# Everything behind the first attention run as one interleaved program over 512-token chunks

**Trace summary.** How to read it: one execution, slowest core, us unless ns; L and a number is a source line. 1 busy time by engine, 2 the same in 40 slices (tenths; PEclk the granted TensorE clock), 3 DMA queues, 4 the chain that set the end, 5 groups by cost and what they waited for, 6 DMA issues and landing times. The chain is left out here.

```text
span 2935.8 us, 35309 instructions; the slowest of 8 cores (2905.1 to 2935.8 us)
## 1 busy us (share of the span) xinstructions
PE 2337.9 (80%) x11156; PEld 1001.6 (34%) x11156; DVE 1114.3 (38%) x2056; ACT 1223.2 (42%) x1734; POOL 166.4 (6%) x271
## 2 busy tenths in 40 slices
PE   4888887878883769999985976666666849999996
PEld 1222222222221324444432633334333314444442
DVE  3444445445553330000022255555555343413420
ACT  1467655667782133113122145565555431111110
POOL 1010111111111000000000000000000000010000
PEclk8899988889887889999997965555555879999998
DMA  8133434534346032332212010000000045575527
GB/s 101 51 105 98 133 101 140 123 105 125 113 142 211 10 72 86 72 72 72 54 33 43 1 30 1 1 1 1 1 1 1 1 63 74 87 83 61 87 22 157
DMA packets 209425, 200.90 MB, mean 68 GB/s; under 512 B 130592, under 2 KB 177696, under 8 KB 208736
## 3 DMA queue, kind: packets, MB, share of 16 engines
q0 software_dynamic: 107328, 139.48, 23.4%
q1 hardware_dynamic: 101920, 59.16, 7.9%
HBM read 228.76 MB, written 25.43 MB: 87 GB/s over the span
## 5 line engine op out<-in xcount | busy, mean ns | idle before, releaser
L642 ACT ACTIVATE P<-S,NEGC 128x1024 bf16<-128x1024 f32 x512 | 551.4, 1122 | 234.7 <-PE S L510 208.3
L527 PE MATMUL G<-P,V 128*128 128x512 bf16 x1024 | 334.5, 411 | 5.8 <-DVE TU L682 4.8
L510 PE MATMUL S<-QP,KP 64*128 64x512 bf16 x1024 | 214.7, 414 | 35.4 <-ACT P L642 27.0
L1032 PE MATMUL PH<-XLNA,W1S 128*128 128x512 bf16 x1024 | 223.5, 382 | 15.2 <-DMA W1S<-w1b 14.1
L1046 PE MATMUL PH<-HSB,W2S 128*128 128x512 bf16 x1024 | 221.3, 379 | 2.1 <-ACT HSB L1057 2.1
L1495 PE MATMUL PGU<-XLN,WGS 128*128 128x512 bf16 x768 | 183.1, 382 | 26.4 <-DMA WUS<-wu 26.4
L1280 PE MATMUL PZB<-Z,ONES_B 1*64 1x256 bf16 x128 | 49.6, 387 | 174.8 <-DVE Y L1419 174.8
L1076 DVE TENSOR_TENSOR X<-X,TF 128x512 f32<-128x512 f32 x32 | 22.1, 692 | 434.1 <-ACT TF L1066 434.1
L1501 PE MATMUL PGU<-XLN,WUS 128*128 128x512 bf16 x768 | 182.7, 381 | 0.0
L1528 ACT ACTIVATE SGT<-PGU 128x512 bf16<-128x512 f32 x96 | 57.3, 597 | 269.7 <-PE PGU L1495 269.7
L1515 PE MATMUL PDN<-HH,WDS 128*128 128x512 bf16 x768 | 166.2, 379 | 2.9 <-DVE HH L1548 2.3
(11 more groups left out here) (208 smaller groups left out, 3263.3 us busy)
## 6 DMA issues: line engine op xcount, KB each, us to landing
WSL<-w POOLq DMA_DIRECT2D x128, 512.0 KB, 4.7
W1S<-w1b SPq DMA_DIRECT2D x16, 1024.0 KB, 5.2
W2S<-w2b SPq DMA_DIRECT2D x16, 1024.0 KB, 6.6
WGS<-wg POOLq DMA_DIRECT2D x12, 1024.0 KB, 9.6
WUS<-wu POOLq DMA_DIRECT2D x12, 1024.0 KB, 13.9
WDS<-wd POOLq DMA_DIRECT2D x16, 768.0 KB, 8.2
RB<-rden SPq DMA_DIRECT2D x64, 128.0 KB, 4.3
w1b<-WTB POOLq DMA_DIRECT2D x32, 256.0 KB, 4.0
```

Of the source, the lines that this page charges most:

```text
L510: m = e.matmul(S[:, (i % 2) * 1024 + aa * 512: (i % 2) * 1024 + aa * 512 + 512], KP[pr % 2][64 * aa:64 * aa + 64, kt * 128:(kt + 1) * 128] ...
L527: m = e.matmul(G[b % 2][:, aa * 512:(aa + 1) * 512], V0[:, v0:v0 + 128], P[i % 4][:, aa * 512:(aa + 1) * 512], start=(kt == 0), stop=(kt = ...
L642: e.activation(P[i % 4][:, :], S[:, (i % 2) * 1024:(i % 2) * 1024 + 1024], AF.Exp, bias=NEGC[pr % 2][:, 0:1]).then_inc(s_exp, 1)
L1032: i = e.matmul(PH1[:, (g % 4) * 512:(g % 4) * 512 + 512], W1S[fb % 2][:, c * 512 + fi * 128: c * 512 + fi * 128 + 128], XLN[:, x0: x0 + 51 ...
```

**Timings so far.**

| quantity | value |
|---|---|
| median of 3 executions | 2946.01 us (2942.69 to 2946.5) |
| profiled execution, span of the slowest core | 2935.8 us |
| spans of the eight cores | 2905.1 to 2935.8 us |
| TensorE matmul busy | 2337.9 us (80%), 11156 instructions |
| ScalarE busy | 1223.2 us (42%) |
| VectorE busy | 1114.3 us (38%) |
| moved by DMA | 200.90 MB |

**Reference program.**

```python
# layer 0: 16-head softmax attention, then a GELU network with ternary weights
x = x + L0_attn(layernorm(x), Wqkv, bqkv, Wo, bo)          # d_model 1024
h = gelu(layernorm(x) @ ternary(W1).T + b1)                # 1024 -> 4096
x = x + h @ ternary(W2).T + b2                             # 4096 -> 1024
# layer 1: 16-head causal attention with a feature map, q and k of 16 features
qf, kf = taylor_exp(q), taylor_exp(k)      # [1, q/d^(1/4), q q^T/(sqrt(2) sqrt(d))]
A = tril(qf @ kf.T);  y = A @ v
z = 1 / (qf . cumsum(kf) + EPS)
x = x + (y * z) @ Wo
# then a gated network, weights int32 times 1/127
h = silu(layernorm(x) @ w_gate.T) * (layernorm(x) @ w_up.T)  # 1024 -> 3072
x = x + h @ w_down.T                                         # 3072 -> 1024
```

**Modification.** The first attention keeps its form. Its output projection and everything behind it become one block, in which every engine walks through its part of one list of work items (`SEQ`) that is made when the program is built. The item names: `W0` and `W1` output projections, `F0a`/`F0b` the two products of the GELU network, `QK`/`V` the projections of the second attention, `G`/`U`/`F1b` those of the gated network, `ST`/`LE`/`AP` layernorm statistics and their use, `S`/`P` scores and values of the second attention, `XL`/`XS` load and store of a residual piece (128 features x 512 tokens).

- Work goes by chunks of 512 tokens; matmul items of different stages, and the steps of the second attention, are interleaved.
- The feature map is not built any more: (q.k + 4)^2 + 16 is 32 times the same polynomial of the score, squared by ScalarE (`Square`, bias 4) with 16 added by VectorE, over all causal key blocks, with no running state and no transposes. Numerator and denominator carry the same factor.
- The residual lives in DRAM (`xr`) and passes through a ring of six SBUF pieces; the last pieces go straight to `out`.
- All weights of these stages are bfloat16 in DRAM. While the first attention runs, GpSimd issues 27 converting DRAM to DRAM transfers (7 of `wsf`, 12 of the gate and up weights, 8 of the down weights). Behind it, GpSimd issues the weight slabs (128 x 4096 bfloat16; 128 x 3072 for `F1b`) into a ring of five, each once for every chunk; the sync engine issues residual pieces and the small transfers of the denominators.
- Matmul results of the dense items go through two PSUM buffers of 128x512.

```diff
+    dram["xr"] = nc.dram_tensor("xr", [3, NT, 8, 128, 512], F32, kind="Internal").ap()
...
+            def cast_weights(k):
+                if k < 7:
+                    e.dma_start(dram["wsb"][k], dram["wsf"][k]).then_inc(d_pc, 16)
+                elif k < 13:
+                    e.dma_start(dram["wgb"][k - 7], dram["wg1"][k - 7]).then_inc(d_pc, 16)
+                elif k < 19:
+                    e.dma_start(dram["wub"][k - 13], dram["wu1"][k - 13]).then_inc(d_pc, 16)
+                elif k < 27:
+                    e.dma_start(dram["wdb"][k - 19], dram["wd1"][k - 19]).then_inc(d_pc, 16)
...
+                if n % 4 == 1:
+                    cast_weights(n // 4)
...
-            for g in range(NFC * NT):
-                tc, fc = divmod(g, NFC)
-                if fc == 0:
-                    e.wait_ge(s_nrm, NB - NT + tc + 1)
-                if g >= 4:
-                    e.wait_ge(o_ev, g - 3)
-                elif g == 0:
-                    e.wait_ge(s_exp, NSTEP)
-                for c in range(NFC):
-                    m = e.matmul(S[:, (g % 4) * 512:(g % 4) * 512 + 512],
-                                 WO0[:, c * 1024 + fc * 128: c * 1024 + fc * 128 + 128],
-                                 Y[:, c * T + tc * 512: c * T + tc * 512 + 512],
-                                 start=(c == 0), stop=(c == NFC - 1))
-                m.then_inc(o_mm, 1)
...
-                if b == NB - 1:
-                    for tc in range(NT):
-                        e.dma_start(
-                            X.rearrange("p (c t) -> p c t", c=NFC)[:, :, tc * 512:(tc + 1) * 512],
-                            dram["x"].rearrange("p (c t) -> p c t", c=NFC)[
-                                :, :, tc * 512:(tc + 1) * 512]).then_inc(d_xr[tc], 16)
...
+    NXP, NWR, NAB, NYU, NQM = 6, 5, 4, 4, 3
...
+        def follow(tok):
+            kind = tok[0]
+            if kind == "XS" and tok[1] + NXP < 4 * NB:
+                later(2, ("XL", tok[1] + NXP))
+            elif kind == "ST":
+                later(1, ("LE", tok[1]))
+                for j in range(4):
+                    later(2 + j // 2, ("AP", tok[1], j))
+            elif kind == "P" and STEPS[tok[1]][2]:
+                w = STEPS[tok[1]][0]
+                later(0, ("E", w))
+                if w % 2 == 1:
+                    p = w // 2
+                    later(1, ("DN", p))
+                    later(3, ("DL", p))
+                    later(5, ("RC", p))
+                    later(5, ("DS", p))
+                    later(7, ("RB", p))
+                    later(9, ("NM", p))
...
+        def step():
+            u = state["u"]
+            w = STEPS[u][0]
+            if FIRST[w] == u:
+                if w % 16 == 0:
+                    seq.append(("QM", w))
+                if w % 16 < 15:
+                    later(0, ("QM", w + 1))
+            seq.append(("S", u))
+            later(2, ("P", u))
+            state["u"] += 1
+        def unit(tok, last):
+            state["acc"] += state["rate"] if state["u"] < state["open"] else 0.0
+            while state["acc"] >= 1.0:
+                state["acc"] -= 1.0
+                if state["u"] < state["open"]:
+                    step()
+            seq.append(tok)
+            tick[0] += 1
+            if last and tok[0] in ("W0", "F0b", "W1", "F1b"):
+                if tok[0] != "F1b":
+                    later(1, ("C", state["ln"], tok[2], state["m"]))
+                later(2, ("XS", state["m"]))
+                state["m"] += 1
+                if tok[0] != "F1b" and tok[2] == 7:
+                    later(3, ("ST", state["ln"], tok[1]))
+                    state["ln"] += 1
...
+        def attention(t, rate):
+            state["open"] = FIRST[16 * t + 15] + len(steps_of(t))
+            state["rate"] = rate
+        for m in range(NXP):
+            seq.append(("XL", m))
+        for kind, c in (("W0", 0), ("W0", 1), ("W0", 2), ("F0a", 0), ("F0b", 0), ("F0a", 1),
+                        ("F0b", 1), ("QKV", 0)):
+            stage(kind, c)
+        attention(0, 0.45)
+        for kind, c in (("F0a", 2), ("W0", 3), ("QKV", 1), ("F0b", 2)):
+            stage(kind, c)
+        attention(1, 0.85)
+        stage("F0a", 3, (8, "W1", 0))
+        stage("QKV", 2)
+        stage("F0b", 3)
+        attention(2, 1.1)
+        stage("F1a", 0, (8, "W1", 1))
+        stage("QKV", 3)
+        stage("F1b", 0)
+        attention(3, 1.2)
+        stage("F1a", 1, (16, "W1", 2))
+        for kind, c in (("F1b", 1), ("F1a", 2), ("W1", 3), ("F1b", 2), ("F1a", 3), ("F1b", 3)):
+            stage(kind, c)
+        while due:
+            tick[0] += 1
+            flush()
+        return seq
...
+        def tail_pe(e):
+            def slab_of(tok):
+                n = SLAB[tok]
+                e.wait_ge(d_wr[n % NWR], 16 * (n // NWR + 1))
+                return WR[n % NWR]
+            def eight(tok, xln, fi):
+                g = GROUP[tok]
+                if g >= 2:
+                    e.wait_ge(ev[g % 2], g // 2)
+                W = slab_of(tok)
+                for c in range(NFC):
+                    i = e.matmul(PD[g % 2][:, :], W[:, c * 512 + fi * 128: c * 512 + fi * 128 + 128],
+                                 xln[:, c * 512: c * 512 + 512], start=(c == 0), stop=(c == NFC - 1))
+                i.then_inc(mm, 1)
+            for tok in SEQ:
+                kind = tok[0]
+                if kind == "W0":
+                    c, fc = tok[1:]
+                    eight(tok, Y0[:, c * 4160: c * 4160 + 4096], fc % 4)
...
+                elif kind == "S":
+                    u = tok[1]
+                    w, segs, _ = STEPS[u]
+                    t, h = divmod(w, 16)
+                    if FIRST[w] == u:
+                        if h == 0:
+                            evicted(e, [GROUP["QK", t, 2], GROUP["QK", t, 3]])
+                        e.wait_ge(a_qm, w + 1)
+                    if u >= 2:
+                        e.wait_ge(a_q, u - 1)
+                    for kt, q0, nq, col in segs:
+                        i = e.matmul(PS[u % 2][:, col:col + nq],
+                                     KF[:, (h // 8) * T + kt * 128: (h // 8) * T + kt * 128 + 128],
+                                     QM[w % NQM][:, q0:q0 + nq], start=True, stop=True)
+                    i.then_inc(a_s, 1)
+                elif kind == "P":
+                    u = tok[1]
+                    w, segs, last = STEPS[u]
+                    t, h = divmod(w, 16)
+                    if FIRST[w] == u:
+                        if h == 0:
+                            evicted(e, [GROUP["V", t, hf, t4] for hf in range(2) for t4 in range(4)])
+                            e.wait_ge(v_one, t + 1)
+                        if w >= 2:
+                            e.wait_ge(a_e, w - 1)
+                    e.wait_ge(a_m, u + 1)
+                    for s, (kt, q0, nq, col) in enumerate(segs):
+                        i = e.matmul(PY[w % 2][:, q0:q0 + nq], V1[:, kt * 1040 + h * 65: kt * 1040 + h * 65 + 65],
+                                     AB[u % NAB][:, col:col + nq], start=(FIRST[w] == u and s == 0),
+                                     stop=(last and s == 1))
+                    i.then_inc(a_p, 1)
...
+        def tail_act(e):
+            for tok in SEQ:
+                kind = tok[0]
+                if kind == "F0a":
+                    c, f = tok[1:]
+                    g = GROUP[tok]
+                    e.wait_ge(mm, g + 1)
+                    e.activation(HB[:, f * 512: f * 512 + 512], PD[g % 2][:, :], AF.Gelu,
+                                 bias=B1[:, f:f + 1]).then_inc(ev[g % 2], 1)
...
+                elif kind == "C":
+                    n, d, m = tok[1:]
+                    key = M_OF[m]
+                    g = GROUP[key if key[0] in ("W0", "W1") else (*key, 3)]
+                    if d == 0:
+                        if n >= 3:
+                            e.wait_ge(mm, USER[n - 3])
+                        if n >= 1:
+                            e.wait_ge(mm, GROUP[LNORM[n - 1]] + 2)
+                    e.wait_ge(ev[g % 2], g // 2 + 1)
+                    e.activation(XLN[n % 3][:, d * 512: d * 512 + 512], XP[m % NXP][:, :], AF.Copy)
+                    e.activation(SQ[:, d * 512: d * 512 + 512], XP[m % NXP][:, :], AF.Square).then_inc(x_c, 1)
...
+                elif kind == "S":
+                    u = tok[1]
+                    _, segs, _ = STEPS[u]
+                    size = segs[1][3] + segs[1][2]
+                    e.wait_ge(a_s, u + 1)
+                    if u >= NAB:
+                        e.wait_ge(a_p, u - NAB + 1)
+                    e.activation(AB[u % NAB][:, 0:size], PS[u % 2][:, 0:size], AF.Square,
+                                 bias=CB[:, 1:2]).then_inc(a_q, 1)
...
+                if kind in ("W0", "F0b", "W1", "F1b"):
+                    c, d = tok[1:3]
+                    if kind in ("F0b", "F1b") and tok[3] != (3 if kind == "F0b" else 2):
+                        continue
```

(219 more changed lines are left out.)

978 lines of the change are left out of this document (255 added, 723 removed).

**Outcome.** Faster: a run takes 11.8% less time than it did.

| | before | after |
|---|---|---|
| median | 2946.26 us | 2606.15 us (three of four executions 2579.08 to 2606.45) |
| ratio | 1 | 0.8825, 95% interval 0.8775 to 0.8876 |
| span of the profiled execution | 2935.8 us | 2604.3 us |
| last matmul of the first attention | 906.7 us | 1064.1 us |
| from there to the end | 2029 us | 1540 us |

In some executions the cores of one die run slower than the others whatever the kernel; the ratios leave those out, the medians move by at most about 2 us with them, and of the experiment with the second attention on its own only one execution, 2807.6 us, is left, and of its profile the rows of core 1, which was among the undisturbed ones, 2785.0 us.

What follows compares the result with a forecast made beforehand. TensorE was taken to bound the part behind the first attention, needing about 1425 us near full clock. 906 + 10 + 25 + 1425 + 35 + 115 + 10 = 2526 us of span; predicted 2510 us, 8 in 10 between 2410 and 2650 us.

Steps and rivals of the forecast that it cites:

- TensorE's work behind the first attention would be 1425 us near full clock: Behind the first attention: 5440 dense matmuls of 512 columns, about 1187 us, plus 237 us for the causal attention's columns.
- The 27 conversions go under the first attention and may add 10 us: In the first attention: converting transfers, 50 MB read, run beneath it, its slabs coming three ahead; may add 10 us.
- 25 us from the end of the attention to the first new matmul: At the joint behind the first attention: last denominators, block change and a first slab of 5.2 us take 25 us.
- 35 us in the projections: Output projections: 30 to 40 us, each wanting 2 MB of slabs and 4 MB of residual pieces in 14 us.
- 115 us for evictions, layernorms and clock: Behind the first attention: 8% of matmul time for evictions through two PSUM buffers, layernorm chains and clock below full.
- 10 us for the end: At the kernel's tail: 10 us added to the span.
- conversions and clock slightly better than that: Whole kernel: with these slightly better than the 2526 us sum assumes, about 2510 us is the likeliest.
- The strongest way to the other side: Behind the first attention: sync queue and PSUM stalls keep clock 0.50, 3790 us, or 3080 us if half; slower given 0.03.

**Why the prediction was right, and where two of its terms were not.**

The prediction was 2510 us, within 2410 to 2650 us; the kernel takes 2606 us, 340 us less than before. The direction and the range hold.

**The main cause of the gain** is that everything behind the first attention takes 1540 us instead of 2029 us. Of these 489 us, 334 us are the second attention: in a stage of its own it took 574 us (from 1708 to 2282 us in the trace before, TensorE at a granted clock of 0.50), and inside the interleaved program 240 us, shown by leaving it out (2359 us, in one execution). The stage as it was in the kernel before (us, busy us and instructions of PE, PEld, DVE, ACT and POOL, clock, DMA share, GB/s):

```profile
1708.00:2282.00 574.00, 378.38 (x2408) 225.43 (x2406) 328.73 (x1114) 339.31 (x737) 0.00 (x0) 0.50 0.02 4
```

How much of the 334 us is the place of its steps and how much their form: with the steps of three of the four chunks put in stretches of their own the kernel took 2807.6 us in one execution, 201 us more, and its part behind the first attention 221 us more on core 1, mostly because TensorE then waited 185 us instead of 13 us for the squared scores. The other 113 to 133 us are a difference and were not run. They hold the cheaper form, the clock (0.50 in the old stage, 1.00 in the stretches of the squared form even on its own) and the place of the first chunk's steps, which stayed interleaved; the runs do not part these.

The last 155 us of the 489 us lie outside the second attention. There TensorE was busy for 1237 us before and for 1188 us in the changed kernel without its second attention, and idle for 219 us and 112 us. So about 107 us are waits that are gone. The largest before were 58 us at the layernorms, 30 us and 26 us for the first weights of the projections and of the gated network, 14 us for those of the GELU network, and about 23 us for the store of the output at the end. The 53 us that the first output projection waited are hardly among them, for the new program waits 41 us at the same place. The other 49 us are shorter work: the kernel before multiplied out the second attention's queries and keys twice, in two layouts, which is 28 us of matmuls, and about 21 us are left for its lower clock in these stages (0.91 up to the second attention and 0.94 behind it, against 0.97 in the changed kernel without it). These parts were not run one by one.

Point by point:

1. *TensorE's work behind the first attention would be 1425 us near full clock* (1187 us by the old rate of a dense matmul, 237 us for the attention's columns). Measured: 1426 us busy, 238 us of them for the attention, at a clock of 0.98 over all of it. Right.
2. *The 27 conversions go under the first attention and may add 10 us.* This step failed: the first attention ended 157 us later. With the conversions left out and the slabs converted on loading it ended 146 us earlier again, and the same conversions put alone into the old kernel cost 144 us. The prediction had looked at what its big transfers need (slabs come three ahead) and not at its smallest: a 4 KB store of reciprocals, on which normalisation, copying out and the next block's matmuls hang one behind the other, landed in 9.0 us instead of 1.4 us, because a conversion that itself took 9 to 13 us was issued just ahead of it in every block. With the same conversions issued half a block away, it landed in 1.8 us and the first attention ended 90 us earlier (67 of 140 us by the median of the eight cores). Of the other 56 us the trace of that run shows a large part to be the same collision with another small transfer: the conversions were then issued about 1 us ahead of the 2 KB stores of the denominators, what waits for these was issued 7.5 to 8.9 us behind them instead of 1.3 to 1.9 us (medians of the cores), and VectorE waited 42 us for the denominators, against 1.1 us at most in the kernels before and after. That this accounts for all of the rest is not shown.
3. *25 us from the end of the attention to the first new matmul.* It was 41 us: 29 us for the last two rounds of reciprocals, and 11 us for the first slab, issued only once they were done, instead of the 5.2 us that a slab of the old network had taken.
4. *35 us in the projections, 115 us for evictions, layernorms and clock, 10 us for the end: 160 us.* Measured: 73 us of idle time in 1499 us. The sum was too large by 87 us, and the term mis-sized most is the 115 us, a plain 8% of the matmul time; TensorE waited 19 us in the first projections, where residual pieces and slabs took 83% of the DMA engines' time, and 54 us in the 1424 us behind. Two PSUM buffers were enough for bursts of eight matmuls.
5. The sum was 2526 us of span, from which the prediction took 16 us more with "conversions and clock slightly better than that". The errors were +147, +16, +1 and -87 us, which gives 2603 us against a measured span of 2604 us. So the total is within its range partly by luck: two large errors have opposite signs. Had the waits been the 160 us of the forecast, the kernel would have taken about 2690 us, outside the range.
6. *The strongest way to the other side*, a starved TensorE at 0.50 clock behind an in-order sync queue, did not come: the granted clock was 0.98.

**What to carry to other kernels.**

A transfer that is "free" because the DMA engines are half idle is not free for a small transfer on which a chain of engines waits: look for the smallest transfer in the loop, and at which moment the new large one is issued against it. Here the moment alone was worth 90 us of 157 us on the slowest core and 67 us of 140 us by the median of the cores, and the kernel with it took 2528 us instead of 2606 us. Then look at the next small transfer of the chain: at the new moment the conversions met the stores of the denominators, and VectorE waited 42 us for what hangs on them. Left out altogether they cost more elsewhere (2563 us), because the slabs then had to be converted as they were loaded. A stage in which other engines square, scale or mask between two short groups of matmuls can be interleaved with dense matmuls of another stage: here it then cost TensorE its own matmuls and hardly more (240 us for 238 us of work).

**What the runs showed of the hardware that was not expected.**

- A 4 KB store from SBUF to DRAM in the sync engine's queue landed in 9.0 us (median) while a converting transfer from GpSimd's queue was in flight (most of them 2 MB to 1 MB), and in 1.4 to 1.8 us without such a transfer or with it issued half a block away. The large one moved in packets of 32 KB that took about 4 us each, the small one in packets of 32 bytes.
- With TensorE busy for 35 of 60 us between waits of at most 2.1 us the granted clock stayed at 1.00 (2.4 GHz); in the old second attention, with TensorE busy for 344 of 520 us and its longest wait at the broadcast of the denominators also 2.1 us, it stood at 0.50 (1.2 GHz). So here the lower busy share had the higher clock; what decides between them is not shown.
- In the kernel after the slowest core was granted 0.99 of the full clock over 1424 us of mostly dense matmuls, and each of the eight 0.99 or 1.00 from 1180 to 2540 us.
